# Transposing the quantized activations by DMA instead of by TensorE in an attention and int8 output stage

## The chip, the cores and the metric

One Trainium2 chip, eight cores, each running the same program on two of the 16 sequences. The time is device microseconds of the slowest core. The engines are TensorE (PE), VectorE (DVE), ScalarE (ACT), GpSimd (POOL) and SyncE (SP), each with its own in-order instruction stream. DMAs are issued from SP's stream and run on 16 DMA engines per core.

## The reference

```python
# x: (16, 2048, 1024) float32, 16 heads of 64
q = (x @ Wq.T) / scale; k = (x @ Wk.T) / scale; v = x @ Wv.T      # scale = 1024 ** 0.25
att = softmax(q k^T per head)                                     # 2048 x 2048 per head
x = layernorm(x + (att @ v) @ Wu.T + bu)
# int8 layer, activations quantized row by row
amax = max(abs(x), axis=-1); x_scale = max(amax, 1e-6) / 127
x_q = clip(round(x / x_scale), -128, 127)
f = (x_q @ weight_q.T) * x_scale * weight_scale + bias
x = layernorm(x + f)
```

## The kernel before

A core takes its two sequences one after another. For each it loads x and the weights, computes the first part of V, K and Q, and then walks through attention: four blocks of 512 query rows (`tg`), eight pairs of heads (`j`), 16 chunks of 128 keys (`sc`), 512 steps in all. A step is two score matmuls (L643, L648), one exponential over both heads on ACT (L652), and two steps later the matmuls of values and denominators (L578, L584, L589, L594).

The output stage works on tiles of 128 rows of the sequence (`tc`), 16 for each sequence, 32 for each core. It is cut into 18 small pieces, which `p3_micros` returns as a list: `m1` to `m2b` multiply by Wu into the single PSUM bank `p3_ps` (L404); `m3` and `m3b` do the first layer normalization and find the row maximum; `m4` quantizes: `L472` scales, `L474` casts to int32, `L475` casts to bfloat16 into `xqb_v` [128 rows x 1024], `L477` adds the bias; `m5` and `m5b` transpose `xqb_v` into `xqT_v`, eight blocks of 128 x 128; `m6` to `m7a` multiply by the int8 weights (L506) into `p3_ps` again, 16 matmuls of 512 columns; `m7b` ends the second normalization and stores the tile (L556). Four of the 18 pieces are empty (`gap`).

What sets the order is the order in which the Python code emits: every engine gets its instructions in that order, with waits on counting semaphores. Every second attention step pops one piece from `p3_queue`, so pieces of finished tiles stand between attention steps of later blocks. That uses up 63 pieces for each block of 512 rows, and each block brings 72. What remains after the last attention step is emitted in a row, with no attention between. This text calls the first part the loop and the second the drain. With 189 pieces popped of 288, the drain holds the last 99 pieces: five whole tiles and the second half of another, from its `m5` on.

SP's stream has, for each tile, the load of the residual rows `xres` (L411, in `m1`) and the store of the result (L556, in `m7b`). Before the second sequence it issues the loads of x and weights, which wait for the end of the first.

The transpose before: eight PE transposes against an identity (L486 in `m5`, L494 in `m5b`) write the PSUM bank `p3_ps` seen as bfloat16, and one DVE copy (L496) brings the whole to `xqT_v` in SBUF.

Of the kernel before, what the change touches and what calls it, by code (L numbers as in the profile page):

```python
# [32 lines left out]
class Sched:  # L33

    SEMS = ("set", "ws0", "ws1", "xs0", "xs1", "xr0", "xr1", "b0", "b1", "b2",
            "st", "pe", "act", "dve", "pool")

    def __init__(self):
        self.ops = {e: [] for e in ("sync", "tensor", "vector", "scalar", "gpsimd")}
# [13 lines left out]
def build_program():  # L53
# [13 lines left out]
    out = nc.dram_tensor("out", [NSEQ, T, D], F32, kind="ExternalOutput").ap()  # L67

    with ExitStack() as ctx:
# [14 lines left out]
        ident_sb = E(nc.sbuf_tensor("ident_sb", [128, 128], BF16))  # L84
# [20 lines left out]
        sem = {n: E(nc.semaphore(n)) for n in Sched.SEMS}  # L105
# [8 lines left out]
        xqi_v = ai[:, 2048:3072]  # L114
# [7 lines left out]
        xqb_v = a[:, 10240:11264]  # L122
        xqT_v = a[:, 11264:12288]
# [3 lines left out]
        xqT_ps = p3_ps.ap().bitcast(BF16)  # L127

        S = Sched()
# [5 lines left out]
                    sem="set")  # L135
        setup_ld = ("set", t_)
# [6 lines left out]
                 rdp[:]]  # L143
        ring2 = [stage[0][:], stage[1][:]]
        ring = {"slots": ring2}
        SLOT_SEMS = ["ws0", "ws1", "xs0", "xs1", "xr1", "b0", "b1", "b2"]
        stage_free = [("pool", 0)] * 8
        stage_n = [0]
        borrow_free = [("pool", 0)]
# [19 lines left out]
        def load_weight(w_ap, slot, is_int8, war_pe, extra=(), dma_extra=()):  # L169
# [3 lines left out]
            for ch in range(nch):  # L173
# [7 lines left out]
                else:  # L181
# [3 lines left out]
                    so, w_ = D * kc + 512 * hh, 512  # L185
                sm = SLOT_SEMS[si]
                tl = S.emit("sync", lambda s, d=dst_st, sr=src: s.dma_start(out=d, in_=sr),
# [15 lines left out]
        def load_x_half(seq, hh, extra=(), dma_extra=()):  # L203
            last = 0
            nslots = len(ring["slots"])
            for pc in range(KC):
                for qq in range(2):
# [4 lines left out]
                    src = x_fm[seq, 128 * pc:128 * (pc + 1), c0:c0 + 512]  # L212
                    sm = SLOT_SEMS[si]
                    tl = S.emit("sync", lambda s, d=d_ap, sr=src:
# [14 lines left out]
        for seq in range(NSEQ):  # L229
# [5 lines left out]
            w8_ready = []  # L235
# [4 lines left out]
            k_last = [0]  # L240
            q_last = [0]
            bias_rdy = [0]

            ring["slots"] = ring8
            dx = bar if seq == 1 else ()
# [145 lines left out]
            def p3_micros(tg_, tc):  # L391
# [3 lines left out]
                st = {}  # L395
# [75 lines left out]
                def m4():  # L471
                    S.emit("vector", lambda v: v.tensor_scalar_mul(  # L472
                        out=tq_v[:], in0=y_v[:], scalar1=rxs[r][:]))
                    S.emit("vector", lambda v: v.tensor_copy(out=xqi_v, in_=tq_v[:]))  # L474
                    st["xq"] = S.emit("vector", lambda v: v.tensor_copy(  # L475
                        out=xqb_v, in_=xqi_v))
                    st["ybb"] = S.emit("vector", lambda v: v.tensor_tensor(  # L477
                        out=ybb_v[:], in0=y_v[:], in1=bia_v[:], op=ALU.add))

                def m5():  # L480
                    for jj in range(4):
                        waits = []
                        if jj == 0:
                            waits = [("dve", st["ev1"]), ("dve", st["xq"]), setup_ld]
                        S.emit("tensor", lambda te, o=128 * jj:
                               te.transpose(xqT_ps[:, o:o + 128],  # L486
                                            xqb_v[:, o:o + 128], ident_sb[:]),
                               waits=waits)

                def m5b():  # L490
                    tpe = 0
                    for jj in range(4, KC):
                        tpe = S.emit("tensor", lambda te, o=128 * jj:
                                     te.transpose(xqT_ps[:, o:o + 128],  # L494
                                                  xqb_v[:, o:o + 128], ident_sb[:]))
                    st["xqT"] = S.emit("vector", lambda v: v.tensor_copy(  # L496
                        out=xqT_v, in_=xqT_ps[:]), waits=[("pe", tpe)], nosync=True)

                def f_half(og, half, extra_waits):
                    tpe = 0  # L500
                    for kc in range(4 * half, 4 * half + 4):
                        waits = list(extra_waits) if kc == 4 * half else []
                        tpe = S.emit("tensor", lambda te, xo=128 * kc,
                                     wo=D * kc + 512 * og,
                                     st_=(kc == 0), sp=(kc == KC - 1):
                                     te.matmul(p3_ps[:], xqT_v[:, xo:xo + 128],  # L506
                                               wslot[0][:, wo:wo + 512],
                                               start=st_, stop=sp),
                                     waits=waits)
                    return tpe  # L510

                def m6():
                    f_half(0, 0, [("dve", st["xqT"])] + list(w8_ready))

                def m6b():
                    tpe = f_half(0, 1, [])
# [7 lines left out]

                def m7a():
                    tpe = f_half(1, 1, [])
                    dq = S.emit("vector", lambda v: v.scalar_tensor_tensor(
                        out=f2_v[:, 512:1024], in0=p3_ps[:], scalar=xsv[r][:],
                        in1=wsc_v[:, 512:1024], op0=ALU.mult, op1=ALU.mult),
                        waits=[("pe", tpe)], nosync=True)  # L530
                    bank7[0] = dq
                    S.emit("vector", lambda v: v.tensor_tensor(
                        out=z2_v[:], in0=f2_v[:], in1=ybb_v[:], op=ALU.add))
                    S.emit("vector", lambda v: v.bn_stats(out=bns2[r][:, 0:6],
                                                          in_=z2_v[:, 0:512]))
                    S.emit("vector", lambda v: v.bn_stats(out=bns2[r][:, 6:12],
                                                          in_=z2_v[:, 512:1024]))
                    S.emit("vector", lambda v: v.bn_aggr(out=mv2[r][:], in_=bns2[r][:]))
                    st["tv2"] = S.emit("vector", lambda v: v.tensor_scalar_add(  # L539
                        out=rin2[r][:], in0=mv2[r][:, 1:2], scalar1=EPS_LN),  # L540
                        waits=[("act", rin2_free[r])])

                def m7b():
# [16 lines left out]

                gap = lambda: None
                return [m1, m1b, m2, m2b, m3, gap, gap, m3b, m4, m5, m5b, m6,
                        m6b, m7, m7a, gap, gap, m7b]

            outn_done = [0, 0, 0]
# [66 lines left out]
            for tg in range(NTG):  # L632
                for j in range(8):
                    for sc in range(NSC):
# [4 lines left out]
                        if sc == 0:  # L639
# [5 lines left out]
                               waits=wsc)  # L645
# [7 lines left out]
                            out=exp_sb[e][:], in_=sc_ps[b][:], func=AF.Exp),  # L653
                            waits=[("pe", t2m), ("pe", attv_tick[ebuf])], nosync=True)
# [77 lines left out]
def _get_nc():  # L732
    if "nc" not in _NC_CACHE:
        _NC_CACHE["nc"] = build_program()
    return _NC_CACHE["nc"]
# [33 lines left out]
if __name__ == "__main__":  # L769
    print("building program...")  # L770
    nc = build_program()
    print("instructions:", nc.n_instructions())
```

How the kernel before makes its waits and increments, by code:

```python
            def replay(eng_name, eng):  # L685
                own = ENG_SEM[eng_name]
                last_wait = {}
                self_serial = eng_name in ("vector", "scalar", "gpsimd")
                k = 0
                for builder, waits, sname, inc, nosync in S.ops[eng_name]:
                    if self_serial and k > 0 and not nosync:
                        eng.wait_ge(sem[own], k)
                    k += inc
                    for w_sem, val in waits:
                        if w_sem == own:
                            continue
                        if last_wait.get(w_sem, -1) >= val:
                            continue
                        eng.wait_ge(sem[w_sem], val)
                        last_wait[w_sem] = val
                    builder(eng).then_inc(sem[sname], inc)
# [3 lines left out]
            @block.sync  # L705
            def _(se):
                replay("sync", se)
                se.wait_ge(sem["st"], total_st)
```

## Time and profile before

| | |
|---|---|
| time, median of 3 runs | 2154.94 us (2151.5 to 2157.16) |
| the profiled execution's own time | 2156.51 us |
| its span, slowest of 8 cores | 2155.0 us (cores 2140.3 to 2155.0) |
| mean granted TensorE clock | 0.896 of full speed (cores 0.894 to 0.897) |
| PE busy | 1637.8 us, 76% |
| ACT busy | 1072.8 us, 50% |
| DVE busy | 796.6 us, 37% |
| DMA traffic | 90.78 MB, mean 42 GB/s |

The profile is of one execution, on the slowest core. The shares of busy time are averages over stages that differ much, so the stretches matter more than the totals: loading and first projections of sequence 1 up to some 120 us, then attention with the remaining projections up to about 410 us, attention with output pieces to 930 us, the drain to 1097 us, and the same once more for sequence 2, whose drain ends the program. Matmuls overlap in the array, so the busy time drawn for PE counts pairs that run side by side.

### The profile page before, as it was taken

What the parts mean: (1) busy time and instruction counts of PE and PEld (TensorE: products, weight loads), DVE (VectorE), ACT (ScalarE), POOL (GpSimd) and SP (SyncE); (2) the same over time, 40 slices, a digit from 0 to 9 for tenths busy, and PEclk for the clock granted to TensorE, in tenths of its full rate; (3) what the DMA queues carried; (4) which work ended last, traced back from release to release, by engine and by line L of the source; (5) the groups of instructions that cost most, each with busy time, mean ns of one, the idle gap of its engine ahead of it and who ended that gap; (6) DMA issues with size and microseconds to landing.
All of it is one profiled execution on the core that took longest, in us unless ns stands there. A gap on an engine that the chain in (4) does not pass through costs nothing.

```text
span 2155.0 us, 25199 instructions; the slowest of 8 cores (2140.3 to 2155.0 us)
## 1 busy us (share of the span) xinstructions
PE 1637.8 (76%) x8960; PEld 515.6 (24%) x8960; DVE 796.6 (37%) x1232; ACT 1072.8 (50%) x1281; POOL 46.6 (2%) x81
## 2 busy tenths in 40 slices
PE   0699995589989989953315999969899899888343
PEld 0233331122222222211102333312222222222111
DVE  1422223134343443355414222231434433444554
ACT  0023434677887777720000233358778877786000
POOL 3000000000000000000020000000000000000000
PEclk9899998799999999976757999989999999999665
DMA  9500003200000001001155000030000010000110
GB/s 239 162 1 1 1 1 122 84 20 21 20 21 20 21 20 36 24 20 39 39 148 184 1 1 1 1 103 26 21 20 21 20 40 20 21 20 20 39 39 30
DMA packets 41160, 90.78 MB, mean 42 GB/s; under 512 B 4688, under 2 KB 6736, under 8 KB 41040
## 3 DMA queue, kind: packets, MB, share of 16 engines
q1 hardware_dynamic: 41040, 89.18, 13.6%
q8 instruction: 75, 1.23, 0.2%
q14 instruction: 45, 0.37, 0.1%
HBM read 72.38 MB, written 16.78 MB: 41 GB/s over the span
## 4 chain that ended last, share of the span: by engine, by line
PE 55%; DVE 15%; ACT 11%; DMA 11%; issue 6%; SPq 1%; DVEq 0%; POOL 0%; ACTq 0%; POOLq 0%
PE op L578 10%; PE sc_ps L643 10%; PE p_ps L302 9%; ACT exp L652 9%; PE p_ps L506 7%; PE den_ps L589 7%; PE p_ps L404 5%; PE p_ps L271 3%; PE sc_ps L271 2%; DMA stage<-wu 2%; DMA outn_alt<-x_fm 2%; DVE amx L464 2%; ACT dtmp L601 1%; DMA xres<-x_tm 1%; PE sc_ps L302 1%
## 5 line engine op out<-in xcount | busy, mean ns | idle before, releaser
L652 ACT ACTIVATE exp<-sc_ps 128x1024 bf16<-128x1024 f32 x1024 | 984.7, 1031 | 536.0 <-PE sc_ps L648 527.4
L578 PE MATMUL op<-exp,v_aug 128*64 128x512 bf16 x1024 | 423.6, 414 | 60.9 <-DVE outn_alt L620 59.7
L584 PE MATMUL op<-exp,v_aug 128*64 128x512 bf16 x1024 | 423.7, 414 | 0.0
L589 PE MATMUL den_ps<-exp,ones 128*64 128x512 bf16 x1024 | 399.8, 390 | 25.1 <-ACT dtmp L601 25.1
L643 PE MATMUL sc_ps<-q_sb,k_sb 64*128 64x512 bf16 x1024 | 399.4, 390 | 19.9 <-ACT exp L652 17.8
L648 PE MATMUL sc_ps<-q_sb,k_sb 64*128 64x512 bf16 x1024 | 404.4, 395 | 0.0
L594 PE MATMUL den_ps<-exp,ones 128*64 128x512 bf16 x1024 | 401.1, 392 | 0.0
L302 PE MATMUL p_ps<-arena,wslot 128*128 128x512 bf16 x896 | 211.3, 378 | 14.3 <-DVE k_sb L310 7.3
L643 PEld LDWEIGHTS sc_ps<-q_sb,k_sb 64*128 64x128 bf16 x1024 | 95.0, 93 | 455.6 <-issue 455.6
L578 PEld LDWEIGHTS op<-exp,v_aug 128*64 128x64 bf16 x1024 | 109.6, 107 | 357.0 <-issue 355.1
L506 PE MATMUL p_ps<-wslot,arena 128*128 128x512 bf16 x512 | 159.1, 451 | 26.2 <-DVE arena L496 14.2
L271 PE MATMUL sc_ps<-wslot,arena 128*128 128x512 bf16 x256 | 66.5, 429 | 136.5 <-POOL arena L220 102.3
L486 PE MATMUL p_ps<-ident_sb,arena 128*128 128x128 bf16 x128 | 16.1, 266 | 172.8 <-DVE arena L475 172.8
L589 PEld LDWEIGHTS den_ps<-exp,ones 128*64 128x64 bf16 x1024 | 113.5, 111 | 39.0 <-issue 39.0
L544 ACT ACTIVATE rln<-rin 128x1 f32<-128x1 f32 x32 | 7.1, 223 | 224.6 <-DVE rin L539 224.6
L594 PEld LDWEIGHTS den_ps<-exp,ones 128*64 128x64 bf16 x1024 | 113.5, 111 | 0.0
L584 PEld LDWEIGHTS op<-exp,v_aug 128*64 128x64 bf16 x1024 | 109.5, 107 | 0.0
L302 PEld LDWEIGHTS p_ps<-arena,wslot 128*128 128x128 bf16 x896 | 79.5, 97 | 123.8 <-issue 44.1
L404 PE MATMUL p_ps<-wslot,arena 128*128 128x512 bf16 x256 | 73.8, 428 | 36.5 <-DVE arena L422 28.4
L648 PEld LDWEIGHTS sc_ps<-q_sb,k_sb 64*128 64x128 bf16 x1024 | 95.1, 93 | 0.0
L195 DVE CAST wslot<-stage 128x512 bf16<-128x512 f32 (+1 forms) x84 | 40.0, 478 | 124.3 <-DMA stage<-wu 40.3
L315 DVE TENSOR_SCALAR q_sb<-p_ps 128x512 bf16<-128x512 f32 x56 | 38.7, 691 | 120.0 <-PE p_ps L302 120.0
(65 smaller groups left out, 1222.0 us busy)
## 6 DMA issues: line engine op xcount, KB each, us to landing
xres<-x_tm SPq DMA_DIRECT2D x32, 512.0 KB, 4.7
out<-arena SPq DMA_DIRECT2D x32, 512.0 KB, 2.9
stage<-wu SPq DMA_DIRECT2D x32, 256.0 KB, 3.0
outn_alt<-x_fm SPq DMA_DIRECT2D x24, 256.0 KB, 7.0
stage<-wv SPq DMA_DIRECT2D x20, 256.0 KB, 3.0
stage<-x_fm SPq DMA_DIRECT2D x16, 256.0 KB, 7.5
xres<-x_fm SPq DMA_DIRECT2D x16, 256.0 KB, 7.6
outn_alt<-wk SPq DMA_DIRECT2D x12, 256.0 KB, 6.3
```

The lines of the kernel that those rows point to most:

```text
L271: te.matmul(p, x_fmb[:, xo:xo + 128], wslot[2][:, wo:wo + 512], start=st_, stop=sp),
L302: te.matmul(p, wslot[sl][:, wo:wo + 128], x_fmb[:, xo:xo + 512], start=st_, stop=sp),
L404: te.matmul(p3_ps[:], outn[p][:, oo:oo + 128], wslot[1][:, wo:wo + 512], start=st_, stop=sp),
L464: S.emit("vector", lambda v: v.reduce_max(out=amx[r][:], in_=y_v[:], axis=AX.X, apply_absolute_value=True))
L506: te.matmul(p3_ps[:], xqT_v[:, xo:xo + 128], wslot[0][:, wo:wo + 512], start=st_, stop=sp),
L578: te.matmul(op[0:64, :], v_aug[:, vo:vo + 64], exp_sb[b][:, 0:512], start=st_, stop=sp, tile_position=(0, 0), skip_group_check=True),
L584: te.matmul(op[64:128, :], v_aug[:, vo:vo + 64], exp_sb[b][:, 512:1024], start=st_, stop=sp, tile_position=(0, 64), skip_group_check=True))
L589: te.matmul(den_ps[0:64, :], ones128[:, 0:64], exp_sb[b][:, 0:512], start=st_, stop=sp, tile_position=(0, 0), skip_group_check=True),
L594: te.matmul(den_ps[64:128, :], ones128[:, 0:64], exp_sb[b][:, 512:1024], start=st_, stop=sp, tile_position=(0, 64), skip_group_check=True))
L643: te.matmul(sc_ps[b][:, 0:512], k_sb[0:64, ko:ko + 128], q_sb[0:64, qo:qo + 512], start=True, stop=True),
L648: te.matmul(sc_ps[b][:, 512:1024], k_sb[64:128, ko:ko + 128], q_sb[64:128, qo:qo + 512], start=True, stop=True))
L652: te_ = S.emit("scalar", lambda s_, b=sbuf_i, e=ebuf: s_.activation(out=exp_sb[e][:], in_=sc_ps[b][:], func=AF.Exp), waits=[("pe", t2m), ( ...
```

## The change

The eight PE transposes and the DVE copy go. In their place SP issues eight DMA transposes, each of a 128 x 128 bfloat16 block, from `xqb_v` straight into `xqT_v`, both in SBUF. Four stand in `m5`, four in `m5b`. They count on the semaphore `b2`; one of the load ring's slots that used `b2` uses the new `b3`.

The waits follow. The first transpose of a tile waits for DVE's L475 of that tile and for the matmuls of `m7a` of the tile before, which read `xqT_v` last. The first int8 matmul (`m6`) waits for the last transpose, and for the DVE step that freed `p3_ps`. DVE's cast to bfloat16 waits for the transposes of the tile before, which read `xqb_v`. `m5` and `m5b` have no work for PE any more, but stay in the list.

```diff
--- before.py
+++ after.py
@@ -33,7 +33,7 @@
 class Sched:
 
     SEMS = ("set", "ws0", "ws1", "xs0", "xs1", "xr0", "xr1", "b0", "b1", "b2",
-            "st", "pe", "act", "dve", "pool")
+            "b3", "st", "pe", "act", "dve", "pool")
 
     def __init__(self):
         self.ops = {e: [] for e in ("sync", "tensor", "vector", "scalar", "gpsimd")}
@@ -143,7 +143,7 @@
                  rdp[:]]
         ring2 = [stage[0][:], stage[1][:]]
         ring = {"slots": ring2}
-        SLOT_SEMS = ["ws0", "ws1", "xs0", "xs1", "xr1", "b0", "b1", "b2"]
+        SLOT_SEMS = ["ws0", "ws1", "xs0", "xs1", "xr1", "b0", "b1", "b3"]
         stage_free = [("pool", 0)] * 8
         stage_n = [0]
         borrow_free = [("pool", 0)]
@@ -240,6 +240,8 @@
             k_last = [0]
             q_last = [0]
             bias_rdy = [0]
+            xqT_war = [0]
+            xqb_war = [0]
 
             ring["slots"] = ring8
             dx = bar if seq == 1 else ()
@@ -473,28 +475,29 @@
                         out=tq_v[:], in0=y_v[:], scalar1=rxs[r][:]))
                     S.emit("vector", lambda v: v.tensor_copy(out=xqi_v, in_=tq_v[:]))
                     st["xq"] = S.emit("vector", lambda v: v.tensor_copy(
-                        out=xqb_v, in_=xqi_v))
+                        out=xqb_v, in_=xqi_v), waits=[("b2", xqb_war[0])])
                     st["ybb"] = S.emit("vector", lambda v: v.tensor_tensor(
                         out=ybb_v[:], in0=y_v[:], in1=bia_v[:], op=ALU.add))
 
                 def m5():
                     for jj in range(4):
-                        waits = []
-                        if jj == 0:
-                            waits = [("dve", st["ev1"]), ("dve", st["xq"]), setup_ld]
-                        S.emit("tensor", lambda te, o=128 * jj:
-                               te.transpose(xqT_ps[:, o:o + 128],
-                                            xqb_v[:, o:o + 128], ident_sb[:]),
-                               waits=waits)
+                        waits = [("dve", st["xq"]), ("pe", xqT_war[0])] \
+                            if jj == 0 else []
+                        st["t5"] = S.emit("sync", lambda s_, o=128 * jj:
+                                          s_.dma_start_transpose(
+                                              xqT_v[:, o:o + 128],
+                                              xqb_v[:, o:o + 128]),
+                                          waits=waits, sem="b2")
 
                 def m5b():
-                    tpe = 0
                     for jj in range(4, KC):
-                        tpe = S.emit("tensor", lambda te, o=128 * jj:
-                                     te.transpose(xqT_ps[:, o:o + 128],
-                                                  xqb_v[:, o:o + 128], ident_sb[:]))
-                    st["xqT"] = S.emit("vector", lambda v: v.tensor_copy(
-                        out=xqT_v, in_=xqT_ps[:]), waits=[("pe", tpe)], nosync=True)
+                        st["t5"] = S.emit("sync", lambda s_, o=128 * jj:
+                                          s_.dma_start_transpose(
+                                              xqT_v[:, o:o + 128],
+                                              xqb_v[:, o:o + 128]),
+                                          sem="b2")
+                    st["xqT"] = st["t5"]
+                    xqb_war[0] = st["t5"]
 
                 def f_half(og, half, extra_waits):
                     tpe = 0
@@ -510,7 +513,8 @@
                     return tpe
 
                 def m6():
-                    f_half(0, 0, [("dve", st["xqT"])] + list(w8_ready))
+                    f_half(0, 0, [("b2", st["xqT"]), ("dve", st["ev1"])]
+                           + list(w8_ready))
 
                 def m6b():
                     tpe = f_half(0, 1, [])
@@ -524,6 +528,7 @@
 
                 def m7a():
                     tpe = f_half(1, 1, [])
+                    xqT_war[0] = tpe
                     dq = S.emit("vector", lambda v: v.scalar_tensor_tensor(
                         out=f2_v[:, 512:1024], in0=p3_ps[:], scalar=xsv[r][:],
                         in1=wsc_v[:, 512:1024], op0=ALU.mult, op1=ALU.mult),
```

Where it moves instructions. First PE in the loop, the first tile of the output stage. Before, at its `m5`: two score matmuls, the transposes with their wait for DVE, then the values and denominators of an earlier step.

```order
L643 MATMUL sc_ps<-q_sb,k_sb 128x512 [waits act]
L648 MATMUL sc_ps<-q_sb,k_sb 128x512
L486 MATMUL p_ps<-ident_sb,arena 128x128 [waits dve,set]
L486 MATMUL p_ps<-ident_sb,arena 128x128 x3
L578 MATMUL op<-exp,v_aug 64x512
L584 MATMUL op<-exp,v_aug 64x512
```

After, the same two score matmuls stand ahead of other attention work, and PE's next instruction of this tile is four attention steps further on, the first group of `m6` (line numbers are a few higher after the change). The wait is for `b2`, the transposes' semaphore.

```order
L648 MATMUL sc_ps<-q_sb,k_sb 128x512 [waits act]
L653 MATMUL sc_ps<-q_sb,k_sb 128x512
L509 MATMUL p_ps<-wslot,arena 128x512 [waits b2,dve]
L509 MATMUL p_ps<-wslot,arena 128x512 x3
L583 MATMUL op<-exp,v_aug 64x512
L589 MATMUL op<-exp,v_aug 64x512
```

The wait has moved from the transposes to the first int8 matmul, and the transposes are out of PE's stream.

Second PE in a drain. Before, the last tile of sequence 1, from the second half of the Wu matmuls (L404) over the transposes to the int8 matmuls (L506):

```order
L404 MATMUL p_ps<-wslot,arena 128x512 [waits dve]
L404 MATMUL p_ps<-wslot,arena 128x512 x7
L486 MATMUL p_ps<-ident_sb,arena 128x128 [waits dve]
L486 MATMUL p_ps<-ident_sb,arena 128x128 x3
L494 MATMUL p_ps<-ident_sb,arena 128x128 x4
L506 MATMUL p_ps<-wslot,arena 128x512 [waits dve]
L506 MATMUL p_ps<-wslot,arena 128x512 x7
```

After, the same place, where L509 is the int8 matmul:

```order
L406 MATMUL p_ps<-wslot,arena 128x512 [waits dve]
L406 MATMUL p_ps<-wslot,arena 128x512 x7
L509 MATMUL p_ps<-wslot,arena 128x512 [waits b2,dve]
L509 MATMUL p_ps<-wslot,arena 128x512 x7
L509 MATMUL p_ps<-wslot,arena 128x512 [waits dve]
L509 MATMUL p_ps<-wslot,arena 128x512 x7
```

The int8 matmul now stands right behind the Wu matmul, with the wait for the transposes between.

Third SP, at the first tile of the output stage. Before, after the constants:

```order
L379 DMA stage<-ws_b 128x512 [waits pool] x2
L411 DMA xres<-x_tm 128x1024
L556 DMA out<-arena 128x1024 [waits dve]
L411 DMA xres<-x_tm 128x1024
L556 DMA out<-arena 128x1024 [waits dve]
```

After:

```order
L381 DMA stage<-ws_b 128x512 [waits pool] x2
L413 DMA xres<-x_tm 128x1024
L487 DMA_TRANSPOSE arena<-arena 128x128 [waits dve]
L487 DMA_TRANSPOSE arena<-arena 128x128 x3
L495 DMA_TRANSPOSE arena<-arena 128x128 x4
L561 DMA out<-arena 128x1024 [waits dve]
L413 DMA xres<-x_tm 128x1024
L487 DMA_TRANSPOSE arena<-arena 128x128 [waits dve,pe]
```

Eight transposes stand between the load of the residual rows and the store of each tile. The order of DVE differs only in that L496 is gone and the cast to bfloat16 has one more wait.

## Rows read from the trace of the kernel before

**Rows 1.** The page's chain of waits, by engine, shares of the span.

```profile
PE 55%; DVE 15%; ACT 11%; DMA 11%; issue 6%; SPq 1%; DVEq 0%; POOL 0%; ACTq 0%; POOLq 0%
```

**Rows 2.** Busy time by stretch: two loop parts, two drains (us, with instruction counts).

```profile
core 3: us, PE busy (x) PEld busy (x) DVE busy (x) ACT busy (x) POOL busy (x), PEclk, DMA share, GB/s
392.00:930.00 538.00, 480.32 (x2914) 139.17 (x2914) 208.34 (x312) 427.64 (x509) 3.68 (x6) 0.96 0.08 25
930.00:1097.00 167.00, 66.97 (x216) 23.48 (x216) 85.96 (x131) 4.46 (x22) 0.00 (x0) 0.69 0.11 32
1460.00:1985.00 525.00, 473.13 (x2866) 136.50 (x2864) 201.93 (x302) 420.31 (x502) 0.61 (x1) 0.96 0.07 22
1985.00:2155.00 170.00, 71.18 (x224) 24.77 (x224) 89.40 (x134) 4.85 (x23) 0.00 (x0) 0.64 0.10 34
```

**Rows 3.** Groups by line: busy us, mean ns of one | idle before, releaser.

```profile
L506 PE MATMUL p_ps<-wslot,arena 128*128 128x512 bf16 x512 | 159.1, 451 | 26.2 <-DVE arena L496 14.2 <-DVE arena L517 12.1
...
L496 DVE COPY arena<-p_ps 128x1024 bf16<-128x1024 bf16 x32 | 22.1, 692 | 46.9 <-PE p_ps L494 46.7
...
L494 PE MATMUL p_ps<-ident_sb,arena 128*128 128x128 bf16 x128 | 18.7, 295 | 0.0
L486 PE MATMUL p_ps<-ident_sb,arena 128*128 128x128 bf16 x128 | 16.1, 266 | 172.8 <-DVE arena L475 172.8
```

**Rows 4.** Waits over the span: us in total, times, longest us.

```profile
PE p_ps L486 <- DVE arena L475: 172.8, 32, 13.0
```

**Rows 5.** Waits, the loop part of sequence 2 (1460 to 1985 us).

```profile
PE p_ps L486 <- DVE arena L475: 28.1, 10, 3.4
```

**Rows 6.** Waits, the drain of sequence 2 (1985 to 2155 us).

```profile
PE p_ps L486 <- DVE arena L475: 55.9, 6, 11.1
```

**Rows 7.** Timeline, a loop tile: start us, us, engine line, [idle before <-releaser].

```profile
454.80 0.69 DVE L475 CAST arena<-arena 128x1024 bf16<-128x1024 int32 x1
...
455.74 0.38 PE L486 MATMUL p_ps<-ident_sb,arena 128*128 128x128 bf16 x4 [3.25 <-DVE arena L475]
...
457.36 0.63 PE L589 MATMUL den_ps<-exp,ones 128*64 128x512 bf16 x1
...
461.36 1.04 PE L506 MATMUL p_ps<-wslot,arena 128*128 128x512 bf16 x4
...
462.57 0.38 PE L589 MATMUL den_ps<-exp,ones 128*64 128x512 bf16 x1
...
463.40 1.94 ACT L652 ACTIVATE exp<-sc_ps 128x1024 bf16<-128x1024 f32 x2 [0.78 <-PE sc_ps L648]
```

**Rows 8.** Timeline, a drain tile of sequence 1.

```profile
1021.02 0.69 DVE L475 CAST arena<-arena 128x1024 bf16<-128x1024 int32 x1
...
1021.86 0.58 PE L486 MATMUL p_ps<-ident_sb,arena 128*128 128x128 bf16 x4 [11.80 <-DVE arena L475]
...
1022.98 0.69 DVE L496 COPY arena<-p_ps 128x1024 bf16<-128x1024 bf16 x1
...
1023.81 3.43 PE L506 MATMUL p_ps<-wslot,arena 128*128 128x512 bf16 x8 [0.94 <-DVE arena L496]
...
1028.25 1.89 PE L506 MATMUL p_ps<-wslot,arena 128*128 128x512 bf16 x8 [1.00 <-DVE arena L517]
```

**Rows 9.** Waits of SP's queue for the stores (L556).

```profile
SPq L699 <- DVE arena L550: 1361.8, 32, 79.5
```

**Rows 10.** Timeline of SP's queue, the first issues of the program.

```profile
1.06 0.39 SPq L134 DMA_DIRECT2D ident_sb<-ident  x1
1.50 0.89 SPq L187 DMA_DIRECT2D stage<-wv  x2
```

**Rows 11.** DMA issues: count, KB each, median us from issue to landing.

```profile
out<-arena SPq DMA_DIRECT2D x32, 512.0 KB, 2.9
...
ident_sb<-ident SPq DMA_DIRECT2D x1, 32.0 KB, 1.8
```

## Prediction

> **What bounds the kernel now.** I read the chain of waits first: it names TensorE for 55% of the span, with DVE 15%, ACT 11% and DMA 11% behind it [rows 1]. Then the stretches [rows 2]. Each of the two sequences has a loop part, in which attention steps and the output stage of finished tiles are interleaved (392 to 930 and 1460 to 1985 us: PE busy 480 of 538 and 473 of 525 us, ACT 428 and 420, granted clock 0.96), and a drain, in which only the output stage is left (930 to 1097 and 1985 to 2155 us: PE busy 67 of 167 and 71 of 170, DVE 86 and 89, clock 0.69 and 0.64). In the loop PE has little slack. In the drain nothing has: it is one serial chain of DVE, PE and ACT work, tile after tile. Any time put between the quantized row block (L475) and the first matmul that uses its transpose (L506) therefore lengthens a drain tile one for one.
>
> Third, PE's wait at the transpose. It stands for 172.8 us over all 32 tiles, 13.0 us at the longest [rows 4]. In the loop of sequence 2 it is 28.1 us in 10 tiles, or 2.8 us each [rows 5]; in its drain 55.9 us in 6 [rows 6]. The order of the program is the same in both sequences, so I count 20 tiles in the loops and 12 in the drains.
>
> **The change, part by part.** I write T for the time from the start of the first DMA transpose of a tile to the landing of the eighth. Everything hangs on T.
>
> *Removed from PE and DVE.* 256 PE transposes, 266 ns (L486) and 295 ns (L494) each as the trace draws them, but pipelined: four occupy 0.38 us at full clock. DVE loses 32 copies of 692 ns, 22.1 us [rows 3]. In the drain these are on the path: L475 ends at 1021.02 + 0.69 = 1021.71, L506 starts at 1023.81, so the old way costs 2.1 us between them [rows 8]. In the loop L475 ends at 454.80 + 0.69 = 455.49 and L506 starts at 461.36, 5.9 us later, but most of it is attention that had to be done anyway [rows 7].
>
> *Moved: PE no longer waits at m5, but at m6.* m5 and m5b now leave PE nothing to do, so the four attention steps between m5 and m6 go ahead first. A slot without output work is bound by the two exponentials, 1.94 us [rows 7], so PE comes to m6 about 3.9 us after it would have come to m5. The row block is complete 2.8 - 0.25 = 2.55 us after that arrival [rows 5, 7], where 0.25 is the gap from L475's end to PE's start at 455.74. A T below some 1.2 us would be hidden. Any longer one is a wait of T + 2.55 + 0.2 - 3.9, that is T - 1.15, with 0.2 for the two semaphore steps (estimated from that 0.25). What stands behind PE's wait is everything: scores of the next step, hence ACT's exponentials, which run dry as two steps are in flight.
>
> *Clock.* In the loop tile the wait of 3.25 us before L486 is followed by matmuls at the lower level: the den matmul takes 0.63 us at 457.36 and 0.38 us again at 462.57 [rows 7]. So before, the cold stretch lies mostly over the two slots without matmul-heavy work and is over by m6. After, it starts at m6: four L506 matmuls take half of 3.43 us instead of 1.04 [rows 7, 8], 0.7 us more, and the following attention steps lose some 1 us more. I take 1.7 us a tile for that later cold stretch; the earlier one is inside the 5.9.
>
> *Sum in the loop.* Per tile, from L475's end to m6: before 5.9 us [rows 7]; after T + 0.2, then 1.7 of cold clock. Change T - 4.0. Twenty tiles: 20T - 80.
>
> *Sum in the drain.* Per tile: before 2.1, after T + 0.2, change T - 1.9. PE is cold at L506 either way (3.43 us for eight at 1023.81, 1.89 at 1028.25 [rows 8]). Twelve tiles: 12T - 22.8.
>
> *SP.* It carries eight transposes a tile between the load of xres and the store. Its queue waits 1361.8 us for the last DVE step before the stores [rows 9], so it has room: the store comes long after, and the next load already stood behind that store. Nothing is queued past the transposes that anybody waits for. The DMA engines are 7% to 8% busy in the loops [rows 2]. DVE's new wait before L475 is for transposes of the tile before, which PE has already waited for: nothing. The wait for PE at SP (xqT still read by m7a of the tile before) was over a tile ago: nothing. The semaphore b3 in place of b2 for the ring slot changes a name.
>
> *T.* No transposing DMA is in the trace, so I bound it. The nearest row is the load of the identity, the same 128x128 bf16, 32 KB: issued in 0.39 us, landed after 1.8 [rows 10, 11]. If eight overlap and only their issue is serial, T = 7 x 0.39 + 1.8 = 4.5 us. If each must be done before the next, T = 8 x 1.8 = 14.4; if only the issue of the next overlaps, 8 x 1.4 + 0.4 = 11.7. From above, eight in a row at the landing of a plain 512 KB store from SBUF, 2.9 us [rows 11], give 23.2. A transposed 256-byte row is scattered over 128 partitions in pieces of 2 bytes, which no plain row of this trace does, so I don't believe in overlap as good as that of plain loads, and take the serial readings, their mean: T = 13.0.
>
> The sum is 20T - 80 + 12T - 22.8 = 32T - 103. For T = 13.0 that is +313 us (loop +180, drain +133), on the profiled execution's 2156.5 us (span 2155.0) 2470 us; it stood 1.6 us above the median of 2154.9, so 2468 on that footing. I say 2470.
>
> The Trainium skill, in "VectorE: DVE Perf Modes", section "The three transpose paths", gives 1309 ns for the crossbar DMA on 128x128 bf16 against 390 ns for TensorE, and says to use TensorE where PSUM will do as destination. No run here shows the first yet. By it an estimate would be 8 x 1.31 + 1.8 = 12.3 us for T, which would make 2446.
>
> **The rivals.**
>
> *Overlapped transposes.* The eight spread over the DMA engines like the plain loads, two of which SP issues in 0.89 us [rows 10]. For it: the DMA engines are idle then, and the blocks are independent. Against it: the 2-byte scatter. T from 4.5 to 9 gives 32T - 103 = +41 to +185, 2196 to 2340. The Trainium skill, "Advanced Engine Details and Errata", section "X-Bar Transpose (TRN2)", says that transposing DMAs are as fast as regular ones. Taken at its word this is the low end of this rival; the trace before can neither confirm nor refuse it.
>
> *Transposes slower than a serial plain load.* T above 16.5, up to the bound of 23.2: 2580 to 2794. For it: pieces of 2 bytes. Against: 32 KB is little, even a 512 KB store lands in 2.9 us.
>
> *Faster than before.* One mechanism: in the loop PE's wait at m5 (2.8 us each) and its cold stretch go, as the transposes land behind the attention steps while PE stays at m6 without waiting long. It decides at 32T = 103, T = 3.2 us. It would need the eight issued at under half the 0.39 us of a plain DMA, for instance 0.1 us each with the landing of 1.8: T = 2.5, -23 us, 2132. Rows 10 speak against it: even plain loads go at 0.39 to 0.45 us.
>
> *It doesn't do what it says.* If PE still waited for DVE at m6 and not for the DMA, T would be out of the sum. The instruction order shows m6 waiting for the transposes' own semaphore, so I give it nothing.
>
> **How the numbers follow.** A difference of 0.3% (6.5 us) is about what a measurement of this kernel can tell from no change. Forecast (T 9 to 16.5, 2340 to 2580 us): 0.55. Overlapped (2196 to 2340): 0.23. Slower still (2580 to 2794): 0.16. Faster: 0.04; within 0.3% (T between 3.0 and 3.4): 0.02. So slower has 0.94. The range leaves out the faster cases, the very end of the overlapped rival and the upper half of the slowest one (T above 19): 2210 to 2660.
>
> **What would show it.** PE's wait for DVE L475 (172.8 us) is gone, and in its place PE waits before L506's first group for a DMA: T - 1.15 = 11.9 us in a loop tile, 237 us over 20; in a drain tile the old mean wait (56 / 6 = 9.3) less 0.25 plus 13.2, or 22 us, 267 over 12: 505 us together. The drains grow from 167 and 170 us by 6 x 11.1 = 67 us each, the loops by 90 us each. The granted clock of the loops falls below 0.96. ACT's exponentials stay at 1031 ns each, the matmul count falls by 256, DVE's busy time by 22 us. SP issues eight transposes a tile, the last landing 13 us after the first started. If the drain grows by under 20 us a sequence, T is under 5 and the overlapped rival holds; over 100 us, T is over 19. If the drains give one T and the loops another by more than 2 us, my split between PE's slack and the wait is wrong. If the sum is right but the wait is not for a DMA, the theory is wrong and not only its size.

## The result and the profile after

The changed kernel takes 2408.34 us (median; before 2156.06 on the same chips), a ratio of 1.117 with an interval of 1.116 to 1.118. Its profiled execution took 2407.09 us, the span 2405.6 us on core 2. Ratios, here and below, leave out disturbed runs, so they are not exactly those of the medians. So it is 252 us slower; the forecast was 2470 us, with 2210 to 2660 as range.

The chain of waits, by engine, against [rows 1]: SP's queue has 12% of it, where it had 1%.

```profile
PE 47%; DMA 12%; SPq 12%; DVE 11%; ACT 10%; issue 7%; POOL 0%; DVEq 0%; ACTq 0%; POOLq 0%
```

PE's matmuls no longer wait for the cast L475 at the transposes ([rows 3, 4]). The first int8 matmul, now L509, waits for a DMA. Its group by line, then the wait over the span:

```profile
L509 PE MATMUL p_ps<-wslot,arena 128*128 128x512 bf16 x468 | 166.0, 488 | 480.8 <-DMA arena<-arena 467.3 <-DVE arena L521 12.1 <-issue 0.4
```

```profile
PE p_ps L509 <- DMA arena<-arena: 467.3, 32, 22.5
```

172.8 us of waiting have become 467.3. The same wait in the loop part of sequence 2 and in its drain, against [rows 5, 6]:

```profile
PE p_ps L509 <- DMA arena<-arena: 108.8, 10, 11.9
```

```profile
PE p_ps L509 <- DMA arena<-arena: 125.2, 6, 22.5
```

That is 10.9 us in a loop tile, where it was 2.8, and 20.9 in a drain tile, where it was 9.3. The stretches, against [rows 2] (us, PE, weight loads, DVE, ACT, POOL busy with counts, granted clock, DMA share, GB/s; each loop ends with its last exponential, as it does there):

```profile
392.00:1003.00 611.00, 474.70 (x2784) 135.07 (x2826) 196.54 (x295) 425.02 (x509) 3.68 (x6) 0.90 0.08 25
1003.00:1221.00 218.00, 60.69 (x172) 19.27 (x176) 85.46 (x128) 4.61 (x23) 0.00 (x0) 0.62 0.10 31
1585.00:2181.00 596.00, 459.74 (x2700) 131.26 (x2738) 194.97 (x292) 410.71 (x495) 0.00 (x0) 0.90 0.08 23
2181.00:2405.00 224.00, 64.01 (x172) 20.06 (x176) 85.65 (x129) 4.90 (x23) 0.00 (x0) 0.61 0.11 33
```

The loops are 73 and 71 us longer, the drains 51 and 54. PE's and ACT's busy time in the loops is much as before, spread over more time, and the granted clock there is 0.90 of full speed where it was 0.96.

A loop tile, against [rows 7]. The cast L475 is now L477.

```profile
453.12 0.69 DVE L477 CAST arena<-arena 128x1024 bf16<-128x1024 int32 x1
...
453.89 5.00 SPq L487 DMA_TRANSPOSE arena<-arena  x4
...
458.93 5.05 SPq L495 DMA_TRANSPOSE arena<-arena  x4
...
465.29 0.14 PEld L509 LDWEIGHTS p_ps<-wslot,arena 128*128 128x128 bf16 x2 [11.12 <-issue]
465.70 1.48 PE L509 MATMUL p_ps<-wslot,arena 128*128 128x512 bf16 x3 [11.23 <-DMA arena<-arena]
...
467.54 0.63 PE L594 MATMUL den_ps<-exp,ones 128*64 128x512 bf16 x1
...
468.85 1.94 ACT L657 ACTIVATE exp<-sc_ps 128x1024 bf16<-128x1024 f32 x2 [13.08 <-PE sc_ps L653]
468.89 0.38 PE L594 MATMUL den_ps<-exp,ones 128*64 128x512 bf16 x1
```

The cast ends at 453.81 us. SP's queue is then busy for 10.1 us with eight DMA_TRANSPOSE, in two runs of four. PE has by then done the attention steps that stand between m5 and m6; it waits 11.23 us, ACT 13.08. The group has three matmuls in the trace where four were issued, and the first weight load starts at 465.29, so the wait really is 0.4 us shorter. It is so in every loop tile. After it PE's clock is at its lower level for about 3 us: the den matmul takes 0.63 us, and 0.38 again at 468.89. A drain tile, against [rows 8]:

```profile
1118.90 0.69 DVE L477 CAST arena<-arena 128x1024 bf16<-128x1024 int32 x1 [0.17 <-DVE arena L476]
...
1119.73 4.92 SPq L487 DMA_TRANSPOSE arena<-arena  x4
1124.69 5.05 SPq L495 DMA_TRANSPOSE arena<-arena  x4
...
1131.09 1.86 PE L509 MATMUL p_ps<-wslot,arena 128*128 128x512 bf16 x4 [21.83 <-DMA arena<-arena]
...
1133.17 1.34 PE L509 MATMUL p_ps<-wslot,arena 128*128 128x512 bf16 x3 [0.22 <-issue]
...
1135.52 1.89 PE L509 MATMUL p_ps<-wslot,arena 128*128 128x512 bf16 x8 [1.00 <-DVE arena L521]
```

From the cast's end (1119.59) to the first int8 matmul (1131.09) are 11.5 us, where 2.1 were. In the loop tile it is 11.5 us too (453.81 to 465.3), where 5.9 were. The chain of waits over the same place (start, us, what) shows how they are made up. There are seven issues, the first of 1.10 us and the others of 1.23, with 0.04 between, and then the eighth DMA with its issue in it:

```profile
1119.73 1.10 SPq L487
...
1120.87 1.23 SPq L487
...
1128.51 2.34 DMA arena<-arena
1130.85 0.24 issue
1131.09 1.86 PE p_ps L509 x4
```

1130.85 - 1119.73 = 11.1 us is T. The transposes land 2.3 us after their issue began (median), against [rows 11], each of them and not only the last:

```profile
arena<-arena SPq DMA_TRANSPOSE x256, 2.3
```

What is slow is their issue: 1.23 us each, against 0.39 for the identity's load [rows 10]. The first of the eight has no other DMA close before it and takes 1.10 us already, so the pace is the issue's own. What is left of a transpose behind its issue, 2.34 - 1.23 = 1.1 us, is over before the next issue is. SP's queue, against [rows 9], waits for DVE in two places now, 1294 us in all, and nobody but PE waits for its transposes:

```profile
SPq L704 <- DVE arena L477: 700.7, 32, 55.3
...
SPq L704 <- DVE arena L555: 593.7, 32, 22.2
```

To compare kernels below I use the time from one tile's store to the next, the mean of nine in a row in each loop and of five in each drain, from the timeline of SP's queue.

| us from store to store | loop 1 | loop 2 | drain 1 | drain 2 |
|---|---|---|---|---|
| before | 47.3 | 47.3 | 30.7 | 30.0 |
| the change | 55.2 | 55.2 | 38.2 | 38.8 |
| PE in the drains | 54.8 | 54.8 | 29.9 | 30.8 |
| PE in the loops | 47.3 | 47.3 | 38.3 | 38.9 |
| four of eight | 50.0 | 49.9 | 34.3 | 33.8 |
| plain copies | 50.1 | 50.3 | 34.1 | 34.0 |
| two slots later | 51.4 | 51.1 | 38.2 | 38.7 |
| one DMA | 46.7 | 46.8 | 30.9 | 30.8 |

The change costs 7.9 us in each of 20 loop tiles, 157 us, and 8.2 in each of 12 drain tiles, 98 us. Together 255 us, against 252 measured.

### The profile page after: what moved, and what is told of

Its sections match the earlier page's. It is cut to its first block, busy times and chain, and to the rows that moved or that the text cites. A ratio compares the mean times of both kernels' runs of the same rounds, so it can differ in the third digit from the quotient of the medians.

```text
span 2405.6 us, 24811 instructions; the slowest of 8 cores (2380.7 to 2405.6 us)
## 1 busy us (share of the span) xinstructions
PE 1602.3 (67%) x8569; PEld 498.8 (21%) x8704; DVE 775.0 (32%) x1200; ACT 1067.6 (44%) x1281; POOL 46.9 (2%) x81
## 4 chain that ended last, share of the span: by engine, by line
PE 47%; DMA 12%; SPq 12%; DVE 11%; ACT 10%; issue 7%; POOL 0%; DVEq 0%; ACTq 0%; POOLq 0%
PE op L583 8%; PE p_ps L304 8%; PE sc_ps L648 8%; ACT exp L657 8%; PE p_ps L509 7%; SPq L487 6%; PE den_ps L594 6%; SPq L495 5%; PE p_ps L406 4%; DMA arena<-arena 3%; PE p_ps L273 2%; PE sc_ps L273 2%; DMA stage<-wu 2%; DVE amx L466 1%; DMA stage<-wv 1%
## 5 line engine op out<-in xcount | busy, mean ns | idle before, releaser
L657 ACT ACTIVATE exp<-sc_ps 128x1024 bf16<-128x1024 f32 x1024 | 979.7, 1035 | 647.5 <-PE sc_ps L653 645.1
L509 PE MATMUL p_ps<-wslot,arena 128*128 128x512 bf16 x468 | 166.0, 488 | 480.8 <-DMA arena<-arena 467.3
L304 PE MATMUL p_ps<-arena,wslot 128*128 128x512 bf16 x868 | 205.6, 378 | 19.4 <-DVE k_sb L312 7.5
L509 PEld LDWEIGHTS p_ps<-wslot,arena 128*128 128x128 bf16 x512 | 50.3, 114 | 572.2 <-issue 554.9
L521 DVE SCALAR_TENSOR_TENSOR arena<-p_ps,xsv,arena 128x512 f32<-128x512 f32 x32 | 24.0, 751 | 416.0 <-PE p_ps L509 415.9
L406 PE MATMUL p_ps<-wslot,arena 128*128 128x512 bf16 x236 | 72.4, 436 | 36.8 <-DVE arena L424 26.6
```

Source lines behind the costliest of these rows:

```text
L304: te.matmul(p, wslot[sl][:, wo:wo + 128], x_fmb[:, xo:xo + 512], start=st_, stop=sp),
L406: te.matmul(p3_ps[:], outn[p][:, oo:oo + 128], wslot[1][:, wo:wo + 512], start=st_, stop=sp),
L509: te.matmul(p3_ps[:], xqT_v[:, xo:xo + 128], wslot[0][:, wo:wo + 512], start=st_, stop=sp),
L657: te_ = S.emit("scalar", lambda s_, b=sbuf_i, e=ebuf: s_.activation(out=exp_sb[e][:], in_=sc_ps[b][:], func=AF.Exp), waits=[("pe", t2m), ( ...
```

## The experiments

The theory after the result: the loss is T, tile by tile, and T is made by the serial issue of eight transposing DMAs, 1.23 us each, on SP's queue. The rivals: the trip through the DMA engines sets it; the drains hardly pay; the loop's loss is the cold clock.

**Where the time is lost.** Two kernels with the DMA transposes in one part only. The TensorE version stands beside the DMA version in both:

```diff
+ use_dma = tc < 10        # in the other kernel: tc >= 10
- m4, m5, m5b, m6,
+ m4, m5 if use_dma else m5_pe, m5b if use_dma else m5b_pe, m6,
```

> DMA transposes only in the 20 loop tiles; the 12 drain tiles transpose on TensorE with the DVE copy, as before the change. Theory (serial issue, paid tile by tile): a tile's step from store to store grew by 7.9 us in the loops and some 8.2 us in the drains, so this removes 12 x 8.2 = 98 us from the changed kernel's 2408: about 2310. Rival (the loss is mostly the clock and the attention steps that run dry in the loops, the drains hardly pay): over 2360.

> The complement: DMA transposes only in the 12 drain tiles, TensorE in the 20 loop tiles. Theory: 2156 + 98 = 2254, and the two halves add up to the whole 252 us. Rival (the drains hardly pay): under 2200.

Measured: 2315.96 us, ratio 1.074 (1.071 to 1.077), and 2254.45 us, ratio 1.049 (1.043 to 1.054). Taken as ratios the two losses add up to 12.2% (11.4 to 13.1) against 11.7% for the whole change. The first is 6 us above what was expected, the second as expected. The drains pay about 40% of the loss, so the rival that they hardly pay falls. In the first of the two, PE's wait at its int8 matmuls for a DMA is left only in the loops; in the drains it waits at the transposes again, for the cast (L478):

```profile
PE p_ps L509 <- DVE arena L478: 114.3, 12, 11.6
```

**Fewer transposes.** The second piece issues none:

```diff
-                    for jj in range(4, KC):
+                    for jj in range(4, 4):
```

> Leaves out the second four transposes of each tile, so half of the int8 matmuls read stale data. Theory (1.23 us of SP's queue and 0.04 of gap for each transpose, one after another): T falls from 7 x 1.27 + 2.3 = 11.2 to 3 x 1.27 + 2.3 = 6.1 us, 5.1 us in each of 32 tiles, 162 us: about 2246. Rival (the landing or the trip of the data sets the time and the transposes overlap): the eight cost about what four cost, 2390 to 2408.

This kernel leaves out half of the transposes; half of its int8 matmuls read what an earlier tile left. Measured: 2259.06 us, ratio 1.048 (1.044 to 1.052), 13 us above the expectation and 149 us below the change: 149 / (4 x 32) = 1.17 us for each transpose left out. In a drain of this kernel the fourth transpose is the last link:

```profile
1062.81 2.33 DMA arena<-arena
```

It started 3.7 us after the first (1059.12 us in the same view), so T = 6.0, 5.1 less than with eight. Each still takes 2.3 us to land:

```profile
arena<-arena SPq DMA_TRANSPOSE x128, 2.3
```

The loop tile lost 5.2 us and the drain tile 4.4: the wait is paid nearly one for one.

**Eight DMAs that don't transpose.**

```diff
-                                          s_.dma_start_transpose(
-                                              xqT_v[:, o:o + 128],
-                                              xqb_v[:, o:o + 128])
+                                          s_.dma_start(
+                                              out=xqT_v[:, o:o + 128],
+                                              in_=xqb_v[:, o:o + 128])
```

> The eight DMAs of a tile copy their blocks without transposing them, so the int8 matmuls read untransposed blocks. Theory (the issue of a transposing DMA is what is slow): issues of 0.39 to 0.43 us, T = 7 x 0.43 + 2 = 5.0 us, 6.2 us less than with transposes in each of 32 tiles, 198 us: about 2210, still slower than before. Rival (a trip through SBUF by eight small DMAs costs this whatever it does): 2390 to 2408.

This kernel leaves out the transposing, not the way through the DMA engines. Measured: 2257.18 us, ratio 1.048 (1.045 to 1.050), 47 us above what I expected. The theory stands, with one number wrong. SP's queue in the first loop tile (start, us, four issues in each row):

```profile
455.81 2.41 SPq L487 DMA_DIRECT2D arena<-arena  x4
458.27 2.47 SPq L495 DMA_DIRECT2D arena<-arena  x4
```

A plain copy from SBUF to SBUF is issued in 0.6 us, not in the 0.39 to 0.43 of the loads. T is 7 x 0.63 + 1.8 = 6.2 us, with the 1.8 from the landing:

```profile
arena<-arena SPq DMA_DIRECT2D x256, 32.0 KB, 1.8
```

This kernel and the one with four transposes have the same T within 0.2 us by quite different means, and the same time within 2 us, the same loop tile and the same drain tile within 0.4. With the order of the pieces as it is, T decides, whatever makes it up.

**More attention in front of the wait.**

```diff
-                return [m1, m1b, m2, m2b, m3, gap, gap, m3b, m4, m5, m5b, m6,
-                        m6b, m7, m7a, gap, gap, m7b]
+                return [m1, m1b, m2, m2b, m3, gap, m3b, m4, m5, m5b, gap, gap, m6,
+                        m6b, m7, m7a, gap, m7b]
```

> The changed kernel with two of the four empty pieces moved in front of m6, so that four more attention steps stand between the issue of the transposes and the wait for them. Work and DMAs are the same. Theory (PE's wait in the loop is T less the attention that fits before it): 2 x 1.94 = 3.9 us less in each of 20 loop tiles, 78 us, nothing in the drains: about 2330, store to store 51.3 us in the loops. Rival (the loop's loss is the cold clock and the refilling of ACT after any wait, whatever its length): 2390 to 2408.

Measured: 2328.07 us, ratio 1.078 (1.073 to 1.084). The loop tile fell by 3.8 and 4.1 us, the drain tile not at all: 80 us from 20 tiles. In the first loop tile T is as before, but PE's wait is 5.83 us:

```profile
465.85 1.87 PE L509 MATMUL p_ps<-wslot,arena 128*128 128x512 bf16 x4 [5.83 <-DMA arena<-arena]
```

Four matmuls still take 1.87 us there, so the lower clock behind the wait stayed, and these 3.9 us were not its doing. What it costs beyond them this kernel doesn't tell.

**The same with TensorE's transposes.** If a slot in front of the wait helps the DMA version, it should help the kernel before, whose PE waits at L486.

```diff
-                return [m1, m1b, m2, m2b, m3, gap, gap, m3b, m4, m5, m5b, m6,
-                        m6b, m7, m7a, gap, gap, m7b]
+                return [m1, m1b, m2, m2b, m3, gap, gap, m3b, m4, gap, m5, m5b, m6,
+                        m6b, m7, m7a, gap, m7b]
```

> The kernel before, TensorE transposes, with one empty piece moved from behind m7a to in front of m5. Theory: PE's 2.8 us wait for the quantized block and the cold clock behind it go from 20 tiles: 2.8 + 1 us or so, 56 to 80 us, about 2085 (ratio 0.965). Rival (the wait only moves, to ACT's Ln in m7b or to the DVE steps behind): 2140 to 2156.

The second takes the piece from between `m3` and `m3b` instead of from behind `m7a`.

> The kernel before with one empty piece moved from between m3 and m3b to in front of m5. Theory: as e6, 2085, if DVE has finished the statistics when ACT comes to m3b one slot sooner. Rival: ACT waits there for DVE and loses what PE gains: 2120 to 2156.

Measured: 2091.91 us, ratio 0.968 (0.964 to 0.973), and 2088.02 us, ratio 0.964 (0.958 to 0.969). The loop tile is 44.1 and 44.0 us, 3.2 less than before. PE's wait for the cast, in the first of them, is 135.4 us for 172.8:

```profile
PE p_ps L486 <- DVE arena L475: 135.4, 30, 11.5
```

Those 37 us are nearly all in the loops, 1.8 for each tile, and not the whole of the 3.2. The rest goes along with the clock: from 460 to 860 us, in its first loop, the granted clock is 1.00, where it was 0.96 in the loops before:

```profile
460.00:860.00 400.00, 374.22 (x2346) 110.21 (x2344) 172.28 (x257) 339.92 (x408) 0.00 (x0) 1.00 0.08 25
```

**One DMA for the whole block.** The view with 128 x 8 x 128 puts the blocks where the eight DMAs put them.

```diff
-                    for jj in range(4):
-                        ... s_.dma_start_transpose(xqT_v[:, o:o + 128], xqb_v[:, o:o + 128])
+                    s_.dma_start_transpose(
+                        xqT_v.rearrange("p (c q) -> p c q", q=128), xqb_v)
-                    for jj in range(4, KC):
+                    for jj in range(4, 4):
```

> One transposing DMA over the whole 128 x 1024 block in place of eight over 128 x 128 (the order in which the blocks land in xqT may differ from the reference's; only its time is read). Theory 1 (the issue costs a fixed 1.23 us an instruction): T = 1.2 + 2.3 = 3.5 us, about 2160 to 2175. Theory 2 (the issue's time is for the data, 1.2 us for each 128 x 128 block): SP is busy for about 9.9 us with it, T stays 11 to 12 us, 2395 to 2420.

Measured: 2148.89 us, ratio 0.993 (0.991 to 0.996): 0.7% faster than before, and some 11% faster than the change. That is 11 us under theory 1's range, whose T was 3.5. Theory 1 holds and theory 2 falls. The issue in the second loop tile and the landings of all 32 DMAs:

```profile
505.01 1.22 SPq L484 DMA_TRANSPOSE arena<-arena  x1
```

```profile
arena<-arena SPq DMA_TRANSPOSE x32, 3.1
```

An issue takes 1.22 us for eight blocks as it took 1.23 for one. From the start of the issue to the landing it is 3.1 us where one block took 2.3, so eight times the data cost 0.8 us more. With this the rival of the trip through the DMA engines falls too. T fell from 11.1 to 3.1. PE's wait in the loop of sequence 1 is 3.1 us a tile:

```profile
PE p_ps L506 <- DMA arena<-arena: 31.3, 10, 6.1
```

**The two gains together.** First one DMA and an empty piece in front of `m6`; then 17 pieces in place of 18; then the 17 with TensorE's transposes.

```diff
# one DMA, 18 pieces (m5b dropped from the list)
+ [m1, m1b, m2, m2b, m3, gap, m3b, m4, m5, gap, gap, m6, m6b, m7, m7a, gap, gap, m7b]
# one DMA, 17 pieces
+ [m1, m1b, m2, m2b, m3, gap, m3b, m4, m5, gap, gap, m6, m6b, m7, m7a, gap, m7b]
# TensorE, 17 pieces
+ [m1, m1b, m2, m2b, m3, gap, m3b, m4, gap, m5, m5b, m6, m6b, m7, m7a, gap, m7b]
```

> One transposing DMA for a tile, and one empty piece moved from between m3 and m3b to in front of m6 (18 pieces as before). Theory: PE's remaining wait in the loop, T of 3.1 + 2.55 + 0.2 - 3.9 = 2.0 us, and the cold clock behind it fit under the extra slot: the loop tile falls from 46.7 to about 44 us, 20 tiles, 54 us below the one-DMA kernel's 2149: about 2095, level with TensorE's transposes in the same list (2088). Rival (the DMA's path saves PE and DVE work that then counts): 2060 or less.

> As e9, with one empty piece behind m7a gone as well: 17 pieces. 189 of 272 pieces are then popped in the loop, the drain has 83 in place of 99. Theory: 16 pieces or 27 us less of drain for each sequence, against 5 more working pieces of 0.8 us in each loop: 2095 - 46 = about 2050. Rival: ACT waits at m7b for the statistics and the loop gives the gain back: 2090 or more.

> The same 17 pieces with TensorE's transposes: one empty piece between m3 and m3b, one in front of m5, one behind m7a. Theory: 2088 - 46 = about 2042, level with e10 within 1%: how the block is transposed hardly matters once nobody waits for it. Rival: one of the two is over 1% ahead.

Measured on one chip, whose kernel before took 2165.93 us: 2075.98 us, ratio 0.959 (0.952 to 0.967); 2054.70, ratio 0.950 (0.943 to 0.956); 2068.94, ratio 0.955 (0.947 to 0.963). The first is 19 us under its expectation, mostly since the loop tile fell to 43.4 us and not to 44. From store to store the loops take 43.4 us, then 41.2 and 41.5, and 42.1 with TensorE; the drains, 30.8 to 31.7 in all three, only hold fewer pieces. The 17 pieces bring 21 us, not the 46 I expected, and 19 with TensorE (2068.94 against 2088.02 on another chip). Part of that was my arithmetic: an empty piece costs nothing in a drain, so what counts is that 99 / 18 = 5.5 tiles became 83 / 17 = 4.9, some 19 us a sequence, less 4 in the loop, 30 us for both. The other 9 us are mostly in the loops: in the profiled executions, from the last exponential to the last store, the two drains did get 20 and 17 us shorter, but the two loops got 8 and 6 us longer, not 4. Why is open. DMA and TensorE differ by 0.6 to 0.9 us a loop tile and by 14 us in all, but their intervals overlap, so which is ahead is open. PE's wait for the DMA in the best version is mostly the drains', where nothing can be put in front of it:

```profile
PE p_ps L498 <- DMA arena<-arena: 154.5, 23, 15.0
```

## Why the prediction came out right, step by step

*The place of the loss* was right. The wait left m5, appeared at m6 against a DMA, and was paid in both parts. Predicted at 505 us together, it was 467.3. The loops were to grow by 90 us each and grew by 73 and 71, the drains by 67 and grew by 51 and 54. DVE's busy time fell by 21.6 us, as said, and ACT's exponentials took 1035 ns for 1031.

*T.* I took 13.0 us from serial readings of the identity's 1.8 us landing. It was 11.1, and for another reason. I thought that the transfers, with their scatter in pieces of 2 bytes, would wait for one another. What is serial is SP's queue: a transpose lands 2.3 us after its issue began, and the next issue began 1.27 us after it. That 13.0 came so near is luck: the mean of my serial readings of a plain load, 14.4 and 11.7, happens to lie near eight issues of a transpose with a landing. With the issue's 1.27 us and the landing's 2.3, the overlapped reading of 7 issues and a landing gives 11.2. So the rival of the overlap had the right form and the wrong number, because it took the issue of a plain load, 0.39 us [rows 10], for that of a transpose. Whether two transposes would overlap in flight no run shows, as each has landed before the issue of the next ends. The Trainium skill's 1309 ns for a 128 x 128 block over the crossbar ("VectorE: DVE Perf Modes", section "The three transpose paths") lies 6% above the 1.23 us of issue, but one DMA over eight blocks landed in 3.1 us, so it can't be read as a cost for each block. Its sentence that transposing DMAs are as fast as regular ones ("Advanced Engine Details and Errata", section "X-Bar Transpose (TRN2)") doesn't hold here for the issue, 1.23 us against 0.59 for a plain copy of the same block. Behind the issue it does: 2.34 - 1.23 = 1.1 us for the transpose and 1.84 - 0.59 = 1.25 for the copy.

*The loop's term*, T - 4.0, was +180 us. With T = 11.1 it gives 7.1 a tile, measured 7.9. In a typical loop tile the way from the cast's end to m6 grew by 11.5 - 5.7 = 5.8 us, where T + 0.2 - 5.9 = 5.4 was expected. That leaves 2.1 us for what comes behind m6, where I had put 1.7 for the cold clock. Nearly the same rest is there at other lengths of T: with four transposes and with plain copies the way is 6.4 and 6.5 us and the rest 2.0 and 2.1, with one DMA 3.4 and 1.7. How much of it is the clock and how much ACT, which has to be filled again after the wait, is open.

*The drain's term*, T - 1.9, was +133 us. With T = 11.1 it gives 9.2 a tile, measured 8.2. In the tile shown the step from cast to matmul did grow by 9.4 us; 1.4 came back since DVE waited 0.3 us and not 1.7 for the residual rows, and 0.6 from the Wu matmuls (2.98 us for 3.55). The first is not the rule: over all tiles DVE's wait for these rows fell from 8.9 to 3.2 us, half a us for each drain tile. Why they came sooner was not tried, and where the rest of the 1.2 us comes from is open.

*The sum*: 32T - 103 at T = 11.1 is 252 us, and 252 were measured. The two errors of 0.8 and 1.0 us a tile have opposite signs, so this agreement is partly luck. Of the 62 us between forecast and result, 1.9 x 32 = 61 are T's.

*Clock.* The loops' granted clock fell to 0.90, as said. In the tile before, PE was at its lower level for 3.5 us (456.93 to 460.4), over attention steps; in the tile after for 3.0 us (465.7 to 468.7), beginning with m6's matmuls. So the cold stretch moved, as predicted, and grew no longer. The lower mean goes with the wait ahead of it, in which PE does next to nothing: from 454 to 466 us, with PE busy for 0.77 us, the granted clock is 0.68.

*The faster rival* was not the one that I priced, but the same change in one DMA in place of eight comes out at T = 3.1 us, just under the turning point of 3.2 (32T - 103 = -4 us), and is 0.7% or 15 us faster than before. The formula has the sign, but not the other 11 us.

## What to carry to other kernels

Count DMAs, not bytes, where a chain waits for several small ones from one queue: T is the number of issues less one, times the issue, plus one landing. Here eight transposing issues made 11.1 us and one made 3.1 for the same data. An in-order engine's wait shrinks by the other work put in front of it, so before changing how a block is transposed, move an empty slot in front of the wait: that alone gave 3% to 4% with no other edit. In a drain, with no other work, only T itself counts.

## What the runs showed of the hardware

- A DMA_TRANSPOSE of 128 x 128 bfloat16 from SBUF to SBUF keeps SP's queue for 1.23 us (1.10 at the first of eight), a plain copy of the same block for 0.59 (0.47 at the first), and one transpose of 128 x 1024 for 1.22. So the time of a transpose's issue did not grow with eight times the data.
- A transpose lands 2.3 us after its issue began, eight blocks in one DMA 3.1 us, a plain copy of one block 1.8 us. The trip of one transpose goes on under the issue of the next (2.3 us to its landing, 1.27 us to the next issue).
- After a wait of 11 us PE ran at its lower level at once, for 3.0 us, and then at its upper one. After the 3.25 us wait before the change it ran for 1.2 us at its upper level, then for 3.5 at the lower one. With one empty piece in front of TensorE's transposes the loops' granted clock was 1.00.
